# A Mamba-2 block with a mixture of experts on one core: the y products on half the weight columns at a time, and finer waits between the conv taps

## The chip, the cores and the metric

The kernel runs on one NeuronCore of a Trainium2 chip. Its engines are TensorE (PE in the profile; its weight loads are PEld), VectorE (DVE), ScalarE (ACT), GpSimd (POOL) and SyncE (SP), which issues transfers; they run side by side, each through its own list of instructions, and meet only at semaphores. The metric is the device time of one execution in microseconds, the median of three runs: 829.1 us (829.06 to 830.06).

## The reference

The input u is 2 sequences of 2048 tokens of 256 values. A Mamba-2 layer is computed for it, added to it and normalised; then each token goes through the one expert of eight (256 to 1024 to 256, GELU) that a router picks, the result times the router's probability is added, and normalised again. What matters here is the middle of the Mamba layer (cut):

```python
zxbcdt = u @ in_proj_w                                   # 256 -> 512 + 768 + 8
conv = sum((xp[:, i:i + L, :] * cw[i] for i in range(4))) + conv_bias   # 4 taps, 768 channels
xBC = conv * jax.nn.sigmoid(conv)
# x: 8 heads of 64; B, C: 128 states
Y_diag = jnp.einsum('bcln,bcsn,bhcls,bcshp->bclhp', C, B, Lmat, x)      # within a chunk
Y_off = jnp.einsum('bcln,bchpn,bhcl->bclhp', C, states, jnp.exp(A_cs))  # from the chunks before
y = Y_diag + Y_off + D_param * x
y = y * (z * jax.nn.sigmoid(z))
y = rms_norm(y) * norm_weight
return y @ out_proj_w
```

All is in fp32.

## The kernel before

It has three phases. In the first, the step sizes dt of all tokens are computed: per pair of chunks four transposes of u (line 526), a product with 8 weight columns (line 536) and transposes back with 8 weight rows (line 544).

The second is a software pipeline over 32 chunks of 128 tokens, 16 of each sequence in turn. Each engine's list is a sequence of steps t (`mamba_steps`: 8 written out, 22 more in a loop of two steps a round, and the last few written out), and in step t an engine works on several chunks at different stages: the projections and the convolution of chunk t, the decay and the scores of chunk t - 1, the y products of chunk t - 2, the norm of t - 3, the output projection of t - 4, the router's logits of t - 6. One step is called a turn below. The order within a turn is written out by hand; semaphores with running counts tie the engines together.

TensorE's turn, in its order: `channels` (line 595: the 768 channels, three tiles of 128 in each of banks 0 and 1, on 128 tokens and 3 of the chunk before), the sums for the decay of chunk t - 1 (line 665), transposes of x (674) and B (679), the scores (680), the z product (686), `u_and_x1` (577, 581: transposes into bank 0), `out_and_logits` (626, 636), `y_products` (648, 650), the transposes of y (700) and the state product (709). Two waits matter. Line 577 overwrites bank 0, so it waits until the first half of the taps, which read that bank, is done. `y_products` waits for the masked decay matrices em of its chunk and for xdt; for each of the 8 heads line 648 multiplies the head's em (128 source tokens by 128 target tokens, the weights) with xdt (128 tokens by 64), and the 8 results lie side by side in bank 5. Line 650 then writes the part of the earlier chunks to bank 6, and raises q_y.

VectorE's turn, in its order: `taps(t, par, 0)` (line 1002: the three earlier taps of the first three channel tiles), the mask of the scores (1012), the two products that make em (1018), `taps(t, par, 1)` for the other three tiles, xdt (1026), then y of chunk t - 2 from banks 6 and 5 (1035, 1047), with the residual and the norm of chunk t - 4 in between (1043, 1052, 1061), D times x and the gate (1056, 1065), the state (1070), the logits' copy (1074) and the normalised rows (1079). ScalarE makes the last tap with the bias (line 814) before VectorE adds the others in place.

The taps are rounds: round k = 0, 1, 2 goes over the three tiles m of a half, each an operation that adds bank * weight to cv in place. Each raises q_conv. Ahead of rounds 1 and 2 stands a wait for all taps so far:

```python
for k in range(HALO):
    if k:
        wait(dve, q_conv, CONV * c + CONV // 2 * n + BANK_TILES * k)
    for m in range(BANK_TILES * n, BANK_TILES * (n + 1)):
```

with HALO = 3, BANK_TILES = 3, CONV = 18.

The third phase routes the tokens and runs the experts on blocks of 128 tokens; nothing of it is changed.

Of the kernel before, what the change touches and what calls it, by code (L numbers as in the profile page):

```python
# [26 lines left out]
P = 128  # L27
NB, L, D = 2, 2048, 256
DI, NS, NH, HD = 512, 128, 8, 64
# [22 lines left out]
BANK_TILES = XT_TILES // 2  # L52
CONV = HALO * XT_TILES
# [20 lines left out]
def wait(eng, sem, n):  # L74

    if not isinstance(n, int) or n > 0:
        eng.wait_ge(sem, n)


def settled(eng, turns):  # L80


    eng.sem_inc(turns, 1)


def edge(eng, sem, c, n):


    if isinstance(c, int):
        wait(eng, sem, n)  # L90


def on(c):

    return not isinstance(c, int) or 0 <= c < NC
# [35 lines left out]
def build(nc, u, in_proj_w, conv_w, conv_b, dt_bias, a_log, d_param, norm_w, out_proj_w,  # L131
# [3 lines left out]
    with ctx:  # L135
# [16 lines left out]
        def carve(*shape):  # L152
            n = int(np.prod(shape))
            v = arena[:, at[0]:at[0] + n]
            at[0] += n
            if len(shape) == 2:
                v = v.rearrange("p (a b) -> p a b", a=shape[0])
            elif len(shape) == 3:
                v = v.rearrange("p (a b c) -> p a b c", a=shape[0], b=shape[1])
            return v  # L160
# [74 lines left out]
        xdt = [carve(NH, HD) for _ in range(2)]  # L235
# [22 lines left out]
        em = [carve(NH, P) for _ in range(2)]  # L258
# [18 lines left out]
        bank = [ctx.enter_context(nc.psum_tensor(f"bank{n}", [P, 512], F32)) for n in range(8)]  # L277

        def conv_in(m, at, n):

            lo = (m % BANK_TILES) * (HALO + P) + at
            return bank[m // BANK_TILES][:, lo:lo + n]

        def sem(name):
            return ctx.enter_context(nc.semaphore(name))
# [29 lines left out]
        q_conv, q_silx = sem("conv_steps"), sem("xs_ready")  # L315
# [26 lines left out]
        def heads(all_chunks, c, n=HD):  # L342

            return (all_chunks[:, bass.ds(c, 1), :].rearrange("p o h -> p (o h)").unsqueeze(2)
                    .broadcast_to([P, NH, n]))
# [169 lines left out]
        def _(pe):  # L515
# [47 lines left out]
            def turn(c, behind):  # L563

                return min(c + behind, NC) if isinstance(c, int) else c + behind
# [73 lines left out]
            def y_products(t, par):  # L639
                c, p = t - 2, par  # L640
                if on(c):


                    wait(pe, q_m, 2 * turn(c, 2))
                    wait(pe, q_xdt, c + 1)
                    edge(pe, q_yv, c, 4 * (c - 1) + 2)
                    for h in range(NH):
                        pe.matmul(bank[5][:, h * HD:(h + 1) * HD], em[p][:, h, :], xdt[p][:, h, :], start=True, stop=True)  # L648
                    wait(pe, q_s, c - 1)
                    pe.matmul(bank[6][:, :], xs[p][:, XD_TILES + 1, :], state[p].rearrange("p h d -> p (h d)"),  # L650
                              start=True, stop=True).then_inc(q_y, 1)

            def step(t, par):
# [3 lines left out]
                if on(c):  # L657
# [29 lines left out]
                    mm.then_inc(q_inz, 1)  # L687

                order = (u_and_x1, out_and_logits, y_products)
                for stage in order if on(t) else order[::-1][:2]:  # L690
                    stage(t, par)
# [30 lines left out]
            for g in range(NC // GT):  # L722
                pe.wait_ge(s_ohs, 2 * g + 2)
                pe.wait_ge(s_ohb, 2 * (g + 1))
                for c in range(GT * g, GT * g + GT):
                    mm = pe.matmul(bank[2][:, 0:values * COLS], oh_slot[g % 2][:, c % GT, :], oh_blk[:, :, c, :],
                                   start=(c == 0), stop=(c == NC - 1))
# [216 lines left out]
        def _(dve):  # L944


            n = [0]
# [46 lines left out]
            def step(t, par):  # L994
                def taps(c, p, n):

                    wait(dve, q_tap, 2 * c + n + 1)
                    for k in range(HALO):
                        if k:
                            wait(dve, q_conv, CONV * c + CONV // 2 * n + BANK_TILES * k)  # L1000
                        for m in range(BANK_TILES * n, BANK_TILES * (n + 1)):
                            dve.scalar_tensor_tensor(out=cv[p][:, m, :], in0=conv_in(m, k, P),  # L1002
                                                     scalar=cw_sb[:, m, k:k + 1], in1=cv[p][:, m, :], op0=ALU.mult,
                                                     op1=ALU.add).then_inc(q_conv, 1)

                if on(t):
                    taps(t, par, 0)
                c, p = t - 1, 1 - par
                if on(c):

                    wait(dve, q_bc, c + 1)
                    dve.tensor_tensor(cbm[p], bank[7][:, P:2 * P], masks[:, M_LE, :], ALU.mult).then_inc(q_cbm, 1)

                    wait(dve, q_y, c - 1)
                    wait(dve, q_cbm, c + 1)
                    for n in range(2):
                        wait(dve, q_exp, 2 * c + n + 1)
                        dve.tensor_tensor(em[p][:, 4 * n:4 * n + 4, :], bank[5 + n][:, :].rearrange("p (h l) -> p h l", h=4),  # L1018
                                          cbm[p].unsqueeze(1).broadcast_to([P, 4, P]), ALU.mult).then_inc(q_m, 1)
                if on(t):  # L1020
                    taps(t, par, 1)
                c, p = t - 1, 1 - par
                if on(c):

                    wait(dve, q_xte, c + 1)
                    dve.tensor_tensor(xdt[p], bank[4][:, :].rearrange("p (h d) -> p h d", h=NH), heads(dt_all, c),
                                      ALU.mult).then_inc(q_xdt, 1)

                c, r, p = t - 2, t - 4, par
                if on(c):  # L1030

                    wait(dve, q_y, c + 1)
                    wait(dve, q_yt, c - 1)
                    wait(dve, q_sq, c - 1)
                    dve.tensor_tensor(y[p], bank[6][:, :].rearrange("p (h d) -> p h d", h=NH), heads(e_all, c),
                                      ALU.mult).then_inc(q_yv, 1)
                if on(r):

                    wait(dve, q_op, r + 1)
                    wait(dve, q_lg, r - 1)  # L1040
                    wait(dve, q_rms, 2 * r + 2)
                    wait(dve, s_ures[p], 8 * (r - p) + 16)
                    dve.scalar_tensor_tensor(out=u_res[p], in0=bank[3][:, 0:D], scalar=rms[:, p:p + 1], in1=u_res[p],
                                             op0=ALU.mult, op1=ALU.add).then_inc(q_r, 1)
                if on(c):
                    wait(dve, q_yv, 4 * c + 1)
                    dve.tensor_tensor(y[p], bank[5][:, :].rearrange("p (h d) -> p h d", h=NH), y[p],
                                      ALU.add).then_inc(q_yv, 1)
                if on(r):

                    wait(dve, q_r, 3 * r + 1)
                    dve.bn_stats(bst[p], u_res[p]).then_inc(q_r, 1)
                if on(c):
                    wait(dve, q_yv, 4 * c + 2)
                    wait(dve, q_xd, c + 1)
                    dve.tensor_tensor(y[p], y[p], xD[p], ALU.add).then_inc(q_yv, 1)
                if on(r):
                    wait(dve, q_r, 3 * r + 2)
                    wait(dve, q_rstd, 2 * (r - 1))
                    settled(dve, s_dve_turns)  # L1060
                    dve.bn_aggr(mv[p], bst[p]).then_inc(q_r, 1)
                if on(c):
                    wait(dve, q_yv, 4 * c + 3)
                    wait(dve, q_silz, c + 1)
                    dve.tensor_tensor(y[p].rearrange("p h d -> p (h d)"), y[p].rearrange("p h d -> p (h d)"), zs[p],
                                      ALU.mult).then_inc(q_yv, 1)

                    wait(dve, q_st, c + 1)
                    wait(dve, q_sd, c + 1)
                    dve.tensor_tensor(state[p], bank[4][:, :].rearrange("p (h d) -> p h d", h=NH), sdec[p],  # L1070
                                      ALU.add).then_inc(q_s, 1)
                if on(t - 6):
                    wait(dve, q_lg, t - 5)
                    dve.tensor_copy(logits[:, bass.ds(t - 6, 1), :].rearrange("p o e -> p (o e)"), bank[3][:, D:D + NE]  # L1074
                                    ).then_inc(q_lge, 1)
                if on(r):

                    wait(dve, q_rstd, 2 * r + 2)
                    dve.tensor_scalar(u_res[p], u_res[p], mv[p][:, 0:1], rstd[:, p:p + 1], ALU.subtract,
                                      ALU.mult).then_inc(q_x1, 1)  # L1080
# [45 lines left out]
            blocks_i, start = tiny[:, 0, :], tiny[:, 1, :]  # L1126
# [127 lines left out]
```

## Time and profile before

| | |
|---|---|
| median of 3 runs | 829.1 us |
| the profiled execution | 829.43 us |
| its span, first to last instruction | 827.6 us |
| TensorE busy | 755.3 us (91%), 4712 matmuls |
| weight loads | 627.6 us (76%), 4712 |
| VectorE busy | 538.3 us (65%) |
| ScalarE busy | 443.9 us (54%) |
| GpSimd busy | 416.8 us (50%) |
| mean granted clock of TensorE | 0.955 |

Busy time is the sum of the times in which an instruction ran. Matmuls overlap: the row of a group gives the start of the first and the time to the end of the last, so n like instructions of duration d in a group that spans s start (s - d) / (n - 1) apart. An fp32 product is two matmuls with a weight load each, so 8 heads are x16. A form such as 128*64 after the tiles' names is rows by columns of the weights, 128x131 the shape that streams.

### The profile page before, as it was taken

Reading aid. Unit: us, or ns where it says so; the run is one execution under the profiler, and the core shown is the slowest. Engines: PE = TensorE matmul, PEld = TensorE weight load, DVE = VectorE, ACT = ScalarE, POOL = GpSimd, SP = SyncE. Lnnn points to the kernel's source line nnn. Section 1 sums busy time; section 2 is a strip of 40 time slices with the busy share of each in tenths; the row PEclk is TensorE's granted clock in tenths of the full one; section 3 lists DMA queues with packets and bytes.
Section 4 is the critical chain, followed back from the end, with each engine's and each line's share of the span. In section 5 each row is a group of like instructions: output and inputs, shape, how many; then the busy total and the mean of one; then the engine's idle time right before and its main releaser. Section 6 shows DMA issues by size and latency. Waiting matters only on the chain.

```text
span 827.6 us, 15998 instructions
## 1 busy us (share of the span) xinstructions
PE 755.3 (91%) x4712; PEld 627.6 (76%) x4712; DVE 538.3 (65%) x1418; ACT 443.9 (54%) x1065; POOL 416.8 (50%) x471
## 2 busy tenths in 40 slices
PE   6967999999999999999999843699999999999993
PEld 3555778777787877778777632599999999999993
DVE  0367999988989898898989739434444444444441
ACT  3447887877778777787777420133333333333330
POOL 0016667667576665756667413434444444444332
PEclk9979999999999999999999965599999999999997
DMA  5545610101101010000100072101101111111100
GB/s 145 180 157 185 212 34 26 40 20 38 32 25 37 20 38 27 30 32 25 38 25 20 26 280 102 39 26 39 32 31 36 40 38 39 39 34 27 39 8 1
DMA packets 35107, 46.83 MB, mean 57 GB/s; under 512 B 5133, under 2 KB 30225, under 8 KB 34930
## 3 DMA queue, kind: packets, MB, share of 16 engines
q1 hardware_dynamic: 20818, 20.12, 8.0%
q10 hardware_dynamic: 10496, 16.78, 5.8%
q0 software_dynamic: 3744, 9.31, 3.8%
q8 instruction: 27, 0.44, 0.2%
q14 instruction: 22, 0.18, 0.1%
HBM read 37.80 MB, written 9.31 MB: 57 GB/s over the span
## 4 chain that ended last, share of the span: by engine, by line
PE 52%; DVE 6%; issue 3%; ACTq 1%; POOL 1%; DMA 0%; DVEq 0%; ACT 0%; POOLq 0%
PE bank L755 17%; PE bank L767 16%; PE bank L626 3%; PE bank L648 3%; PE bank L595 2%; PE bank L650 2%; PE bank L686 2%; DVE arena L1002 1%; PE bank L744 1%; PE bank L636 1%; PE bank L709 1%; PE bank L665 1%; ACTq L851 1%; PE bank L577 1%; PE bank L700 1%
## 5 line engine op out<-in xcount | busy, mean ns | idle before, releaser
L1002 DVE SCALAR_TENSOR_TENSOR arena<-bank,arena 128x128 f32<-128x128 f32 x576 | 166.2, 345 | 12.3 <-ACT arena L814 6.5
L755 PE MATMUL bank<-arena 128*128 128x128 f32 x1248 | 148.0, 277 | 0.3 <-issue 0.3
L439 POOL TENSOR_TENSOR one_pass<-arena 128x1024 fp32r<-128x1024 f32 x64 | 120.1, 1898 | 50.4 <-DVE arena L989 50.4
L755 PEld LDWEIGHTS bank<-arena 128*128 128x128 f32 x1248 | 144.7, 194 | 0.7 <-issue 0.6
L767 PE MATMUL bank<-arena 128*128 x624 | 141.0, 379 | 0.0
L937 ACT ACTIVATE arena<-bank,arena 128x128 f32<-128x128 f32 x312 | 89.2, 369 | 84.8 <-PE bank L755 84.8
L767 PEld LDWEIGHTS bank<-arena 128*128 128x128 f32 x624 | 115.6, 190 | 14.1
L595 PEld LDWEIGHTS bank<-arena 128*128 128x128 f32 x768 | 93.8, 194 | 19.9 <-issue 13.9
L595 PE MATMUL bank<-arena 128*128 128x131 f32 x768 | 94.9, 280 | 4.9 <-DVE arena L1002 2.9
L1206 DVE TENSOR_TENSOR arena<-bank,arena 128x256 f32<-128x256 f32 x39 | 16.6, 425 | 117.2 <-PE bank L767 117.2
L429 POOL TENSOR_TENSOR arena<-arena 128x512 f32<-128x512 f32 x32 | 33.5, 1047 | 99.7 <-ACT arena L878 99.7
L929 ACT COPY arena<-bank 128x256 f32<-128x256 f32 x39 | 14.5, 373 | 124.5 <-PE bank L744 124.5
L505 POOL TENSOR_SCALAR arena<-arena 128x1 f32<-128x1 f32 x39 | 8.9, 229 | 137.3 <-DVE arena L1215 137.3
L814 ACT ACTIVATE arena<-bank,arena 128x128 f32<-128x128 f32 x192 | 70.3, 457 | 2.4 <-PE bank L595 2.3
L648 PE MATMUL bank<-arena 128*128 128x64 f32 x512 | 63.1, 276 | 1.3 <-DVE arena L1018 1.2
L626 PE MATMUL bank<-arena 128*128 128x256 f32 x256 | 61.8, 383 | 2.5 <-DVE arena L1074 2.1
L491 POOL DMA_INDIRECT arena<-x_rows,arena x39 | 57.9, 1486 | 11.2 <-issue 7.7
L648 PEld LDWEIGHTS bank<-arena 128*128 128x128 f32 x512 | 59.9, 192 | 2.7 <-DVE arena L1018 2.6
L686 PE MATMUL bank<-arena 128*128 128x512 f32 x128 | 60.3, 593 | 0.0
L905 ACT COPY arena<-bank 128x512 f32<-128x512 f32 x32 | 18.8, 587 | 74.5 <-PE bank L700 74.5
L1193 DVE COPY arena<-arena 128x2048 f32 x39 | 47.6, 1221 | 10.8 <-PE bank L755 9.7
L626 PEld LDWEIGHTS bank<-arena 128*128 128x128 f32 x256 | 46.5, 191 | 9.3 <-issue 3.3
(168 smaller groups left out, 1287.4 us busy)
## 6 DMA issues: line engine op xcount, KB each, us to landing
arena<-in_L_ffn_W ACTq DMA_DIRECT2D x16, 1024.0 KB, 7.6
arena<-in_L_attn_u SPq DMA_DIRECT2D x64, 128.0 KB, 2.1
arena<-in_L_attn_u SPq DMA_DIRECT2D x16, 256.0 KB, 2.8
x_rows<-arena SPq DMA_DIRECT2D x32, 128.0 KB, 1.7
arena<-in_L_attn_in_proj_w SPq DMA_DIRECT2D x1, 1280.0 KB, 6.7
arena<-in_L_ffn_b SPq DMA_DIRECT2D x1, 1024.0 KB, 10.0
arena<-x_rows,arena POOLq DMA_INDIRECT x39, 3.4
out<-arena POOLq DMA_INDIRECT x39, 2.5
```

The lines of the kernel that those rows point to most:

```text
L439: pool.tensor_tensor(ub[part], heads(values, c, P), masks[:, M_LE, :].unsqueeze(1) .broadcast_to([P, NH, P]), ALU.mult).then_inc(q_ub, 1)
L491: pool.indirect_dma_start(xg[c % ROWS], None, x1_rows[:, :], bass.IndirectOffsetOnAxis(ap=idx_i[:, c:c + 1], axis=0), bounds_check=limit_i ...
L595: mm = pe.matmul(conv_in(m, 0, HALO + P), w_in[:, k, lo:lo + P], uT[p][:, k, :], start=(k == 0), stop=(k == KD - 1))
L626: mm = pe.matmul(bank[3][:, 0:D], yT[:, k, :], w_out[:, k, :], start=(k == 0), stop=(k == KI - 1))
L648: pe.matmul(bank[5][:, h * HD:(h + 1) * HD], em[p][:, h, :], xdt[p][:, h, :], start=True, stop=True)
L686: mm = pe.matmul(bank[2][:, :], uT[p][:, k, HALO:], w_in[:, k, 0:DI], start=(k == 0), stop=(k == KD - 1))
L755: mm = pe.matmul(bank[(1, 6)[p] + m // 4][:, (m % 4) * P:(m % 4 + 1) * P], w1_cur[p][:, k, m * P:(m + 1) * P], xgT[p][:, k, :], start=(k = ...
L767: mm = pe.matmul(bank[3 + p][:, 0:D], hT[p][:, k, :], w2_sb[:, bass.ds(e, 1), k, :] .rearrange("p o d -> p (o d)"), start=(k == 0), stop=( ...
L814: mm = act.activation(cv[p][:, m, :], conv_in(m, HALO, P), ACT.Identity, bias=cb_sb[:, m:m + 1], scale=cw_sb[:, m, HALO:TAPS])
L937: mm = act.activation(hT[p][:, m, :], bank[(1, 6)[p] + n][:, (m % 4) * P:(m % 4 + 1) * P], ACT.Gelu, bias=b1_cur[p][:, m:m + 1])
L1002: dve.scalar_tensor_tensor(out=cv[p][:, m, :], in0=conv_in(m, k, P), scalar=cw_sb[:, m, k:k + 1], in1=cv[p][:, m, :], op0=ALU.mult, op1=AL ...
L1193: dve.tensor_copy(w1_cur[p].rearrange("p k f -> p (k f)"), w1_sb[:, bass.ds(e, 1), :, :] .rearrange("p o k f -> p (o k f)")).then_inc(g_cu ...
```

## The change

For each head, line 648's product becomes two: one for the target tokens 0 to 63 and one for 64 to 127. Each has 64 columns of em as weights and the same xdt as the moving operand, and writes its own 64 partitions of bank 5. What is computed is the same. 32 matmuls with 32 weight loads of 64 columns stand where 16 with 128 columns stood. Nothing is changed in the waits around them.

In `taps`, the wait stands within the loop over the tiles, ahead of each tap of rounds 1 and 2, and its count is that of the tap of the same tile in the round before, three taps earlier.

```diff
                     for h in range(NH):
-                        pe.matmul(bank[5][:, h * HD:(h + 1) * HD], em[p][:, h, :], xdt[p][:, h, :], start=True, stop=True)
+                        for lo in range(0, P, HD):
+                            pe.matmul(bank[5][lo:lo + HD, h * HD:(h + 1) * HD], em[p][:, h, lo:lo + HD], xdt[p][:, h, :],
+                                      start=True, stop=True)
                     wait(pe, q_s, c - 1)
...
                     for k in range(HALO):
-                        if k:
-                            wait(dve, q_conv, CONV * c + CONV // 2 * n + BANK_TILES * k)
                         for m in range(BANK_TILES * n, BANK_TILES * (n + 1)):
+                            if k:
+                                wait(dve, q_conv, CONV * c + CONV // 2 * n + BANK_TILES * (k - 1) + m % BANK_TILES + 1)
                             dve.scalar_tensor_tensor(out=cv[p][:, m, :], in0=conv_in(m, k, P),
```

## Rows read from the trace of the kernel before

**Rows 1.** Stretches of the span: each engine's busy us (instructions), granted clock, DMA share, GB/s.

```profile
76.00:162.00 86.00, 84.33 (x513) 65.31 (x511) 79.75 (x214) 67.55 (x141) 58.34 (x58) 1.00 0.26 82
162.00:436.00 274.00, 271.03 (x1662) 213.15 (x1663) 243.39 (x674) 207.75 (x442) 180.23 (x190) 1.00 0.10 30
```

**Rows 2.** Waits of VectorE (total, times, longest); idle before line 577; both 162 to 436 us.

```profile
DVE arena L1035 <- PE bank L650: 21.4, 21, 1.1
  issue: 20.3, 21
  DVE arena L1002: 1.8, 10
```

**Rows 3.** One turn in order: start, us, engine, line, operation, count, idle before it.

```profile
302.78 2.67 DVE L1002 SCALAR_TENSOR_TENSOR arena<-bank,arena 128x128 f32<-128x128 f32 x9
303.54 1.88 PE L686 MATMUL bank<-arena 128*128 128x512 f32 x4
305.59 0.43 PE L577 MATMUL bank<-arena 128*128 128x128 f32 x2 [0.17 <-DVE arena L1002]
...
307.09 2.67 DVE L1002 SCALAR_TENSOR_TENSOR arena<-bank,arena 128x128 f32<-128x128 f32 x9
308.18 1.98 PE L648 MATMUL bank<-arena 128*128 128x64 f32 x16
309.99 1.08 PE L650 MATMUL bank<-arena 128*128 128x512 f32 x2
311.38 0.69 DVE L1035 TENSOR_TENSOR arena<-bank,arena 128x512 f32<-128x512 f32 x1 [1.03 <-PE bank L650]
312.20 2.88 PE L595 MATMUL bank<-arena 128*128 128x131 f32 x24
...
315.81 2.67 DVE L1002 SCALAR_TENSOR_TENSOR arena<-bank,arena 128x128 f32<-128x128 f32 x9
316.62 1.88 PE L686 MATMUL bank<-arena 128*128 128x512 f32 x4
318.61 0.43 PE L577 MATMUL bank<-arena 128*128 128x128 f32 x2
```

**Rows 4.** The chain of waits around line 577: start, us, what.

```profile
304.86 0.61 DVE arena L1002 x2
305.47 0.12 issue
305.59 0.43 PE bank L577 x2
```

**Rows 5.** Matmuls of an earlier turn, as in rows 3.

```profile
121.92 1.88 PE L686 MATMUL bank<-arena 128*128 128x512 f32 x4
123.65 0.41 PE L577 MATMUL bank<-arena 128*128 128x128 f32 x2
```

**Rows 6.** Taps of one half turn in three narrow stretches, as in rows 3.

```profile
302.78 0.87 DVE L1002 SCALAR_TENSOR_TENSOR arena<-bank,arena 128x128 f32<-128x128 f32 x3
303.31 1.25 DVE L1002 SCALAR_TENSOR_TENSOR arena<-bank,arena 128x128 f32<-128x128 f32 x4
304.86 0.60 DVE L1002 SCALAR_TENSOR_TENSOR arena<-bank,arena 128x128 f32<-128x128 f32 x2
```

**Rows 7.** Weight loads of y in that turn; all by line (busy us, mean ns, idle).

```profile
308.15 1.87 PEld L648 LDWEIGHTS bank<-arena 128*128 128x128 f32 x16
L648 PEld LDWEIGHTS bank<-arena 128*128 128x128 f32 x336 | 39.2, 192 | 0.0
```

**Rows 8.** First phase, matmuls and loads of other forms in order, as in rows 3.

```profile
21.70 0.66 PE L526 MATMUL bank<-arena 128*128 128x128 f32 x4
22.29 1.03 PE L536 MATMUL bank<-arena 128*8 128x256 f32 x4
22.29 0.10 PEld L536 LDWEIGHTS bank<-arena 128*8 128x8 f32 x2 [0.17 <-issue]
23.25 0.61 PE L544 MATMUL bank<-arena 8*128 8x8 f32 x4
23.79 0.44 PE L526 MATMUL bank<-arena 128*128 128x128 f32 x2
```

## The prediction

> **What bounds the kernel now.** I read the busy time by stretch first, then the waits, then one turn in order of time, and last the short rows that price the parts.
>
> The span divides into a first phase (to 76 us), the loop over the 32 chunks (76 to some 450 us) and the experts. Only the loop holds what is changed. From 162 to 436 us TensorE is busy 271.0 of 274 us at a granted clock of 1.00, VectorE 243.4 [rows 1]. That TensorE is the busiest does not yet say that it alone sets the turn, so the waits: VectorE idles 21.4 us in 21 turns, 1.0 us each, at line 1035, where it waits for TensorE's y products; TensorE stands before its line 577, where the weight loads idle 20.3 us in 21 turns, with 1.8 us more put down to VectorE's taps of line 1002 [rows 2]. So each engine waits for the other once a turn.
>
> One turn shows the ring [rows 3]. From one tap group of line 1002 (302.78) to the same in the next turn (315.81) is 13.03 us. TensorE's four products of line 686 start at 303.54; the rows span 1.88 us, the last of the four lasts 0.59, so it starts at 304.83. One such product takes (1.88 - 0.59) / 3 = 0.43 us of stream, so line 577 could start at 305.26. It starts at 305.59, after the taps, which end at 302.78 + 2.67 = 305.45. TensorE loses 0.33 us there; in the turn after it, 316.62 + 1.29 + 0.43 = 318.34 against 318.61, 0.27. I take 0.30. The chain of waits goes the same way: taps, line 577, then TensorE's work to the next line 577 [rows 4]. The other side of the ring: line 650 ends, VectorE's line 1035 starts at 311.38 after 1.03 us idle, and VectorE then works through to the taps at 315.81 that release line 577 at 318.61.
>
> So in this stretch two things lie close together: the ring at 13.03 us a turn and TensorE's own work at 13.03 - 0.30 = 12.73. There are 22 such turns (some 160 to 436 us). In the turns before, TensorE does not stand there: the last of line 686 starts at 121.92 + 1.88 - 0.59 = 123.21, and 0.43 later, at 123.64, line 577 goes (123.65) [rows 5]. I count 9 turns in which TensorE's work alone counts: 31 in all, of 32 chunks.
>
> **The taps.** A half turn has 3 rounds of 3 taps. Three taps span 0.87 us, two 0.60, so within a round the next starts 0.60 - 0.34 = 0.26 us after the last. Four taps that take in one change of round span 1.25 us, so that step costs 1.25 - 0.87 = 0.38 [rows 6]. The difference, 0.12 us, is the wait of a whole round: the last tap of it has to end (0.34) before the next starts. After the change a tap waits for the one three places before it, which started 3 x 0.26 = 0.78 us earlier and ended 0.4 us ago. Both round changes become ordinary steps: 2 x 0.12 = 0.24 us a half turn, 0.25 with rounding. Each half gets 6 waits where it had 2, and in the loop each wait compares with a computed value. VectorE's sequencer has 0.26 us for each step and the operations at lines 1035 to 1079, nearly each with waits ahead of it, follow one another without a gap in the turn shown, so I cost these at nothing; if each held up its tap by 0.03 us, the gain of 0.25 would be gone. Behind a waiting tap stand the other taps and line 1012, and for these wait line 577 and, through em, the y products: this is the ring. Only the first half's 0.25 us counts in it. The second half (307.09 to 309.76) is followed by line 1026 and then 1.03 us of idle, so its 0.25 us turns into waiting.
>
> Ring after the taps alone: 13.03 - 0.25 = 12.78; TensorE 12.73. So what is late next is still the ring, by a hair. Worth 22 x 0.25 = 5.5 us.
>
> **The y products.** Eight heads give 16 pairs of weight load and matmul now (two passes of fp32 each), 32 after. The weight loads set their pace: 16 loads in 1.87 us, 0.192 the last, so (1.87 - 0.192) / 15 = 0.112 us each, while 64 streamed columns need half of the 0.11 us that the 131 columns of line 595 take (24 in 2.88 us). From the first y matmul (308.18) to the first of line 650 (309.99) is 1.81 us [rows 3, 7].
>
> No row has a load of 64 columns. One of 8 is there, in the first phase: two loads lie 0.10 - 0.09 = 0.01 us apart [rows 8]. Between 0.01 for 8 and 0.112 for 128 a straight line gives 0.057 for 64. Then 32 loads one after another take 32 x 0.057 = 1.82 us against 16 x 0.112 = 1.79: +0.03 us.
>
> Between forms of the weights TensorE shows a cost that the loop does not have now, where every load is 128 x 128. In the first phase the weights go 128*128, 128*8, 8*128 and back [rows 8]. The last of the four transposes starts at 22.36 - 0.27 = 22.09; 0.11 later would be 22.20, the first 128*8 starts at 22.29: 0.09 lost. The last of these starts at 23.32 - 0.38 = 22.94, its stream is (1.03 - 0.38) / 3 = 0.22, so 23.16 against 23.25: 0.09. From 8*128 back: 23.86 - 0.25 + 0.11 = 23.72 against 23.79, 0.07; and the second transposition follows the first after 0.17 (two span 0.44) in place of 0.11, since its weights were not loaded ahead: 0.13 in all. The y products with 64 columns would stand between two such changes in each turn: 0.12 going in (0.09, and a part of the first load uncovered) and 0.13 going out to line 650. 0.25 us a turn.
>
> Bounds of the y part, in us a turn against 1.81 now. Below: the two halves have separate columns and separate output partitions; if their loads and matmuls went side by side, a head would take 2 x 0.057, eight of them and one at the end 0.97, and with no cost of a change the part is 0.84 shorter. Above: no row has pairs closer together than 0.11 us for long; if a pair cannot be issued faster, 32 take 3.58 and with the changes the part is 1.79 + 0.25 = 2.04 longer. I take one after another with both changes: 0.03 + 0.25 = +0.28. It is nearest to the rows of loads: in every one the next load begins when the one before has put in its columns. The order of the code speaks for it too: lo changes only after both passes of one half, so each pass has its neighbour on its own half, and a load of the other half stands behind a matmul that has yet to start.
>
> The Trainium skill, TensorEngine Tiling (Array Packing), Key Properties, says that a change of tiling mode drains TensorE; the first phase agrees with 0.09 us. The same list says that different tiles can load and multiply in parallel; no row here shows two tiles in turns. The sum would be the 806 of the first rival if that held for the loads.
>
> **The sum.** In the 22 turns of the ring, TensorE's part of it (line 577 to 650) has the y products in it: 13.03 - 0.25 + 0.28 = 13.06, TensorE itself 12.73 + 0.28 = 13.01. So +0.03 x 22 = +0.7 us. In the 9 others the taps give nothing: +0.28 x 9 = +2.5. Together +3.2. The profiled execution took 829.43 us (span 827.6), which is 0.3 over the median of 829.1, so 832.6 for it and 832.3 in the median; I say 832.
>
> **Rivals.**
> Side by side (ends on the other side). The two halves of a head overlap, the part takes 0.97 + 0.25 = 1.22, 0.59 less than now. Ring 13.03 - 0.25 - 0.59 = 12.19, TensorE 12.14, VectorE's own work 13.03 - 1.03 - 0.50 = 11.50: no new bound. 22 x 0.84 + 9 x 0.59 = 23.8 us: 805.6, say 806. For it: nothing that the halves share but the rows of the array and the stream of em's and xdt's partitions. Against it: the order of passes, and that the matmuls' queue would have to look two loads ahead. It decides as soon as the part is less than 0.18 us longer than now (22 x 0.25 / 31).
> The Trainium skill, TensorE: Matmul & The Clock Gate, What overlaps and what doesn't, has loads overlap running matmuls only where the row groups differ; here line 595's loads overlap its own matmuls with the same rows, so the trace disagrees with it for whole loads.
> Half way (loads of alternate heads overlap now and then): 0.3 us shorter a turn net of the changes, 829.1 - 5.5 - 9.3 = 814.
> No cost of changing the form, one after another: +0.03 a turn. 22 x 0.22 - 9 x 0.03 = 4.6 faster, 824.5. Against it: all three kinds of change in the first phase cost something.
> Issue bound: 22 x (2.04 - 0.25) + 9 x 2.04 = 57.7 slower, 887. For it: the number of pairs per us doubles. Against it: the first and second matmul of a stage come within 0.03 us of each other in places.
> The taps' waits do not do what they say, as six waits a half cost what two rounds did: 31 x 0.28 = 8.7 slower, 838.
>
> **Chances.** One after another with changes 0.42, side by side 0.27, half way 0.08, no cost of changing 0.08, issue bound 0.06, taps without effect 0.06, else 0.03. What a measurement of this kernel can tell from no change is 0.2%, 1.7 us: 827.4 to 830.8. The likeliest case's own range is 828 to 836 (0.25 for the two changes may be 0.15 to 0.35); 0.10 of its 0.42 lies within 0.2%, the rest above. Faster: 0.27 + 0.08 + 0.08 and a little = 0.44; the same 0.12; slower 0.44. The range: 804 to 837 leaves out the issue bound, a part of the last case, and the lower part of side by side, together just under 2 in 10.
>
> **What would show it.** Nine taps of line 1002 should span 0.34 + 8 x 0.26 = 2.42 us in place of 2.67. Loads of the y products should be 0.057 us apart, 32 in a turn, all one after another; if side by side is right, two loads start within 0.02 us of each other and the part takes 1.2 us. The step from the last y matmul to the first of line 650 should be some 0.1 us longer than a plain step. Line 577 should stand some 0.05 us a turn, and line 1035 still wait for line 650, longer than now as VectorE has saved 0.5 us: 1.5 us. A turn of 12.2 us would make the forecast wrong on the faster side, one over 13.3 on the other.

## The result, and the profile after

The changed kernel takes 804.4 us (median of 4 runs, 804.2 to 808.5) against 829.5 us for the kernel before beside it: a ratio of 0.971, 95% interval 0.968 to 0.974. The forecast was 832, slower; the measured time is that of the first rival, side by side (806). It lies 0.4 us above the lower end of the stated range, and on the other side of no change. The granted clock of TensorE in the loop is 1.00 in both kernels, so the clock has no part in it.

The same turn as in [rows 3], in the changed kernel: start, us, engine, line, operation, count, idle before. Two lines were added at 648, so 648 is now 649, and each line behind it has a number two higher: 650 is 652, 686 is 688, 1002 is 1004, 1035 is 1037.

```profile
290.28 1.88 PE L688 MATMUL bank<-arena 128*128 128x512 f32 x4
292.21 0.43 PE L577 MATMUL bank<-arena 128*128 128x128 f32 x2
...
294.44 0.51 PE L636 MATMUL bank<-arena 128*128 128x8 f32 x4
294.87 1.01 PEld L649 LDWEIGHTS bank<-arena 128*64 128x64 f32 x32
294.87 1.15 PE L649 MATMUL bank<-arena 128*64 128x64 f32 x32
...
295.95 1.13 PE L652 MATMUL bank<-arena 128*128 128x512 f32 x2
297.39 0.69 DVE L1037 TENSOR_TENSOR arena<-bank,arena 128x512 f32<-128x512 f32 x1 [0.68 <-PE bank L652]
...
301.82 2.41 DVE L1004 SCALAR_TENSOR_TENSOR arena<-bank,arena 128x128 f32<-128x128 f32 x9
302.62 1.88 PE L688 MATMUL bank<-arena 128*128 128x512 f32 x4
304.36 0.43 PE L577 MATMUL bank<-arena 128*128 128x128 f32 x2
...
314.12 2.42 DVE L1004 SCALAR_TENSOR_TENSOR arena<-bank,arena 128x128 f32<-128x128 f32 x9 [0.22 <-issue]
316.67 0.43 PE L577 MATMUL bank<-arena 128*128 128x128 f32 x2
```

Twice as many y products (32 for 16) span 1.15 us where 16 spanned 1.98. From their first matmul to the first of the next line it is 295.95 - 294.87 = 1.08 us, for 1.81 before. Nine taps span 2.41 us for 2.67. Two turns take 316.67 - 292.21 = 24.46 us, 12.23 each, for 13.03.

Two narrow stretches show why the loads are so short in sum. Each is the weight loads of line 649 from the first on:

```profile
294.87 0.14 PEld L649 LDWEIGHTS bank<-arena 128*64 128x64 f32 x2
294.87 0.20 PEld L649 LDWEIGHTS bank<-arena 128*64 128x64 f32 x4
```

The median load lasts 0.138 us, the first ones 0.133. Two of them span 0.14: the second starts 0.007 us after the first. Four span 0.20, so the third and fourth start 0.055 and 0.062 after it. A load of 64 columns takes its half of the array 0.055 to 0.058 us, and the other half takes one at the same time.

The waits of the stretch from 160 to 414 us, for those in [rows 2] (total, times, longest), and the idle time before line 577:

```profile
DVE arena L1037 <- PE bank L652: 13.9, 21, 0.7
DVE arena L1004 <- issue: 2.5, 10, 0.5
...
  issue: 15.8, 20
  DVE arena L1004: 0.3, 1
```

VectorE waits 0.66 us a turn for TensorE where it waited 1.0 (13.9 over 21 turns). Line 577's loads idle 0.8 us a turn for 1.0; the stall of the matmuls behind it, reckoned as in the prediction, is 292.21 - (290.28 + 1.29 + 0.43) = 0.21 us in one turn and 304.36 - (302.62 + 1.72) = 0.02 in the next. The ring still sets the turn, TensorE's own work being 0.12 us less. VectorE now idles 0.22 us ahead of the first tap in every second turn, with no releaser. The kernel before idled there too, for 0.09 us (302.27 + 0.42 to the tap at 302.78), too short for a note of its own in a row:

```profile
302.27 0.42 DVE L1079 TENSOR_SCALAR arena<-arena 128x256 f32<-128x256 f32 x1
```

So the step ahead of that tap is 0.13 us longer.

Where the 25.2 us of the two profiled spans (827.6 and 802.4) come from: between the first of these turns and the last transposes of the loop (162.1 and 435.7 before, 157.3 and 414.3 after) lie 21 turns of 13.03 and 12.24 us, 16.6 us. The turns ahead of them give 4.8, what follows 3.8, with four more y parts in it.

### The profile page after: what moved, and what is told of

Read it like the earlier page. It is cut to its first block and busy times, and to the rows that moved or that the text cites. A ratio compares the mean times of both kernels' runs of the same rounds, so it can differ in the third digit from the quotient of the medians.

```text
span 802.4 us, 17198 instructions
## 1 busy us (share of the span) xinstructions
PE 731.7 (91%) x5224; PEld 603.4 (75%) x5224; DVE 526.7 (66%) x1418; ACT 444.0 (55%) x1065; POOL 419.4 (52%) x471
## 5 line engine op out<-in xcount | busy, mean ns | idle before, releaser
L1004 DVE SCALAR_TENSOR_TENSOR arena<-bank,arena 128x128 f32<-128x128 f32 x576 | 154.3, 343 | 9.1 <-ACT arena L816 6.5
L757 PEld LDWEIGHTS bank<-arena 128*128 128x128 f32 x1248 | 144.4, 194 | 0.7 <-issue 0.6
L769 PEld LDWEIGHTS bank<-arena 128*128 128x128 f32 x624 | 115.6, 190 | 14.1
L595 PEld LDWEIGHTS bank<-arena 128*128 128x128 f32 x768 | 93.5, 194 | 19.4 <-issue 13.9
L1208 DVE TENSOR_TENSOR arena<-bank,arena 128x256 f32<-128x256 f32 x39 | 16.6, 425 | 117.3 <-PE bank L769 117.3
L626 PEld LDWEIGHTS bank<-arena 128*128 128x128 f32 x256 | 46.1, 190 | 9.9 <-issue 3.5
L498 POOL DMA_INDIRECT out<-arena x39 | 40.7, 1043 | 17.7 <-issue 10.1
L1020 DVE TENSOR_TENSOR arena<-bank,arena 128x512 f32<-128x512 f32 x64 | 41.2, 686 | 6.4 <-DVE arena L1014 2.5
```

Source lines behind the costliest of these rows:

```text
L595: mm = pe.matmul(conv_in(m, 0, HALO + P), w_in[:, k, lo:lo + P], uT[p][:, k, :], start=(k == 0), stop=(k == KD - 1))
L626: mm = pe.matmul(bank[3][:, 0:D], yT[:, k, :], w_out[:, k, :], start=(k == 0), stop=(k == KI - 1))
L757: mm = pe.matmul(bank[(1, 6)[p] + m // 4][:, (m % 4) * P:(m % 4 + 1) * P], w1_cur[p][:, k, m * P:(m + 1) * P], xgT[p][:, k, :], start=(k = ...
L769: mm = pe.matmul(bank[3 + p][:, 0:D], hT[p][:, k, :], w2_sb[:, bass.ds(e, 1), k, :] .rearrange("p o d -> p (o d)"), start=(k == 0), stop=( ...
```

## The experiments

Eleven kernels were run. Each was timed beside the kernel before; the medians of that were 829.4 to 829.7 us throughout. The changed kernel was not run again beside them, and its four executions spread from 804.2 to 808.5 us, so differences to it of 1 or 2 us are not resolved by medians. Where such a difference matters, the 21 turns of the traces are compared: 273.6 us before, 257.1 in the changed kernel. The start of the loop moves from kernel to kernel: the fourth pair of line 577's transposes stands at 76.6 us in the changed kernel and at 79.0 in the one with logits in halves, with the same code ahead of it.

**The taps alone.** The diff's second part without its first.

> The finer waits between the taps alone; the y products as before. Theory (each half turn loses 0.25 us of VectorE, 22 turns are set by the ring through line 577): the ring falls from 13.03 to some 12.80 us, TensorE's own work is 12.73, so 22 x 0.23 = 5 us faster, 824.5. If the step ahead of the loop's first tap, which the changed kernel shows 0.13 us longer in every second turn, comes with these waits, 12.85 and 825.5. Rival (the waits only shift VectorE's idle time to line 1037): within 0.5 us of before.

Measured: 822.4 us, ratio 0.992 (0.991 to 0.994), so 7.2 us faster. In the trace two turns take 301.34 - 275.68 = 25.66 us, 12.83 each: 0.20 less, within 0.02 of 0.25 - 0.065 (half of the 0.13 us, which comes every second turn).

```profile
275.68 0.43 PE L577 MATMUL bank<-arena 128*128 128x128 f32 x2
...
285.89 2.41 DVE L1002 SCALAR_TENSOR_TENSOR arena<-bank,arena 128x128 f32<-128x128 f32 x9
288.44 0.43 PE L577 MATMUL bank<-arena 128*128 128x128 f32 x2
294.07 0.69 DVE L1035 TENSOR_TENSOR arena<-bank,arena 128x512 f32<-128x512 f32 x1 [1.26 <-PE bank L650]
298.80 2.42 DVE L1002 SCALAR_TENSOR_TENSOR arena<-bank,arena 128x128 f32<-128x128 f32 x9 [0.22 <-issue]
301.34 0.43 PE L577 MATMUL bank<-arena 128*128 128x128 f32 x2
```

Nine taps span 2.41 and 2.42 us, and the saved time of the second half turns up as VectorE's longer wait at line 1035 (1.26 for 1.03). The 0.22 us ahead of the first tap is here too, without halved products: it comes with the finer waits. The 21 turns give 3.9 us (269.7 for 273.6) of the 7.9 by which this profiled span, 819.7, is the shorter. The rest lies where I had counted nothing: the turns before reach line 577 2.3 us earlier (159.8 for 162.1) and some 1.7 us come behind the loop, where kernels with the same code behind the loop differ by about 1 (392.6 us from the loop's last transposes to the end with halves far apart, 391.3 on one half only).

**The y products alone.** The diff's first part without its second.

> The y products in halves alone; the taps' waits as before. Theory (the two halves load and multiply side by side, the stretch from the first y matmul to line 1037's operation is 0.61 us shorter): ring 13.03 - 0.61 = 12.42, 22 x 0.61 + 9 x 0.65 = 19.3 us faster, 810. Rival (the y products give all of the gain, the taps none): 804.4, as the changed kernel.

Measured: 812.3 us, ratio 0.980 (0.978 to 0.981), 17.3 us faster.

```profile
284.58 0.43 PE L577 MATMUL bank<-arena 128*128 128x128 f32 x2
...
294.21 2.67 DVE L1004 SCALAR_TENSOR_TENSOR arena<-bank,arena 128x128 f32<-128x128 f32 x9
297.02 0.43 PE L577 MATMUL bank<-arena 128*128 128x128 f32 x2 [0.17 <-DVE arena L1004]
...
309.43 0.43 PE L577 MATMUL bank<-arena 128*128 128x128 f32 x2
```

The turn is 12.44 and 12.41 us, as 13.03 - 0.61 gives. The idle time ahead of the first tap is 0.11 us in every second turn, near the 0.09 of before and not 0.22, as expected if that comes with the finer waits. The whole is 2 us short of the 19.3 expected: outside the 21 turns the trace gives 4.2 us, where 9 x 0.65 had been counted. The two parts sum to 24.5 us, the whole change gives 25.1: they add, as two terms of one ring do.

**Halves far apart.**

```diff
-for h in range(NH):
-    for lo in range(0, P, HD):
+for lo in range(0, P, HD):
+    for h in range(NH):
```

> The changed kernel with the two loops over the y products exchanged: all eight heads of target tokens 0 to 63, then all eight of 64 to 127. Theory A (each half of the array takes its own work from a queue that looks only a few instructions ahead): the halves are too far apart to overlap, 32 pairs one after another at 0.057 us, y part 1.8 us in place of 0.93, 31 x 0.85 = 26 us slower than the changed kernel, 830. Theory B (a half takes its instructions from far ahead): still side by side, 804.

Measured: 828.2 us, ratio 0.999 (0.998 to 1.001). Nothing of the gain of the y products is left; against the taps alone (822.4 us) this order costs 5.8 us.

```profile
295.71 1.90 PE L649 MATMUL bank<-arena 128*64 128x64 f32 x32
295.71 1.76 PEld L649 LDWEIGHTS bank<-arena 128*64 128x64 f32 x32
```

The same 32 pairs on the same two halves span 1.90 us. The loads, (1.76 - 0.138) / 0.058, take 28 steps where 32 in a row have 31. So all run one after another save three at the join. Theory B, a reach far ahead, has fallen. The forecast of theory A holds; that a queue is the reason is not shown.

**One half only.** Both products of a head into partitions 0 to 63 (`bank[5][0:HD, ...]`).

> The changed kernel, but both products of a head write partitions 0 to 63 of bank 5, so that all 32 pairs use the same half of the array; the results of target tokens 64 to 127 are left out (the second product overwrites the first). Theory (the gain is two halves side by side; one 64-column load costs 0.057 us): 32 x 0.057 = 1.8 us for the y part, 830 in all. Rival (the gain is a cheaper load of 64 columns, whichever half): y part 0.93 us, 804.

Measured: 832.3 us, ratio 1.004 (1.003 to 1.005), slower than before.

```profile
280.52 0.43 PE L577 MATMUL bank<-arena 128*128 128x128 f32 x2
...
296.26 2.08 PE L649 MATMUL bank<-arena 128*64 128x64 f32 x32
296.26 1.94 PEld L649 LDWEIGHTS bank<-arena 128*64 128x64 f32 x32
298.27 1.13 PE L652 MATMUL bank<-arena 128*128 128x512 f32 x2
...
306.83 0.43 PE L577 MATMUL bank<-arena 128*128 128x128 f32 x2
```

(1.94 - 0.138) / 31 = 0.058 us from load to load, the 0.057 of the straight line in the prediction. This kernel is what the forecast described: loads one after another, both changes of form, the taps' gain; and it takes the time forecast, 832. The price of the y part was near: the turn is (306.83 - 280.52) / 2 = 13.16 us, 0.33 over the kernel with the taps alone, for 0.28 forecast. That the totals agree so closely is in part luck. The turn was to be 13.06, and the 21 turns take 276.4 us, 2.8 more than before; the stretches outside them, forecast 2.5 us longer, came out 0.9 shorter.

Both products of a head write the same place here, which could itself keep them apart. With halves far apart no two products share a place, and the loads of one half lie the same 0.058 us apart. What no run separates is the half of the array's columns from the half of the bank's partitions: the kernels change both together.

**Two heads of a half at a time.** The order (0, h), (0, h + 1), (64, h), (64, h + 1).

> The changed kernel with the y products in the order: two heads for target tokens 0 to 63, then the same two for 64 to 127, and so on. With all of one half first, only the last product of the one (two passes) ran beside the first of the other. Theory (a half may run one product ahead of the other's): each group hides one of four products, save that the next group's first can hide the last one too; 16 products in 8 or 9 slots of 0.116 us if every neighbour pair of unlike halves overlaps, y part 1.0 us; rival (only a strict alternation overlaps): 12 slots or more, 1.4 us.

Measured: 805.9 us, one execution.

```profile
296.18 1.20 PE L649 MATMUL bank<-arena 128*64 128x64 f32 x32
```

1.20 - 0.22 (the last matmul) = 0.98 us, 17 steps of 0.058 where strict alternation takes 16: almost all still overlaps. A half may run one product ahead of the other. Together with the kernel of halves far apart this bounds the reach: there the other half's first three passes ran beside the last three of this half's sixteen, and not earlier.

**Quarters.** `range(0, P, 32)`, four products of 32 weight columns a head.

> The changed kernel with the y products in quarters: four products of 32 weight columns a head, 64 pairs a turn. Theory (quarters run side by side too, but each still streams 64 columns, 0.056 us, and four starts 0.007 us apart fit in that): y part 0.93 us as with halves, 804. Rival A (the load sets the pace, 32 columns cost half of 64): 0.5 us, 31 x 0.4 = 13 us faster, 791. Rival B (64 pairs cannot be issued that fast): y part over 1.2 us, 813 or more.

Measured: 805.7 us, ratio 0.973 (0.971 to 0.974): as with halves.

```profile
294.47 1.11 PE L649 MATMUL bank<-arena 128*32 128x64 f32 x64
```

64 pairs span 1.11 us, 32 spanned 1.15. Each quarter still streams 64 columns, 16 times, and that is the floor now: (1.11 - 0.22) / 16 = 0.056 us, what 64 columns need. Rival A, a pace set by the loads, has fallen; a pair can be issued at least every 0.014 us, so rival B too.

**The logits in halves.** The same cut for line 636, whose weights are 128 columns and whose stream is 8.

> The changed kernel with the router's logits (weights 128 columns, 8 columns stream) in halves of 64 weight columns as well. Theory: each half takes 4 passes of 0.058 us beside the other, 0.23 in place of 0.45 us, and no change of form stands between them and the y products any more, only one ahead of them; 0.2 us a turn, in the ring and in TensorE's own work: 31 x 0.2 = 6 us faster, 798. Rival (the logits stand in the shadow of another wait): 804.

Measured: 802.2 us, ratio 0.969 (0.967 to 0.970), some 2 us below the changed kernel and not 6. Two turns take 292.87 - 268.64 = 24.23 us, 12.12 each, 0.11 less.

```profile
268.64 0.43 PE L577 MATMUL bank<-arena 128*128 128x128 f32 x2
...
292.87 0.43 PE L577 MATMUL bank<-arena 128*128 128x128 f32 x2
...
295.19 0.41 PE L637 MATMUL bank<-arena 128*64 128x8 f32 x8
295.44 1.13 PE L651 MATMUL bank<-arena 128*64 128x64 f32 x32
```

From the first logits' matmul to the first y product it is 0.25 us for 0.43, but the first now starts after the change of form (295.19 for 295.09, as the last of line 626 would allow), which takes 0.1 back that I had not counted.

**The output product ahead of the transposes.** TensorE's order becomes 626, 577, 581, 636.

> The changed kernel with line 626's output product moved ahead of line 577's transposes in TensorE's turn, so that 1.7 us of work lies before the wait for the first taps. Theory (the ring through line 577 sets the turn at 12.24 us, TensorE's own work is 12.12): the stall there, 0.23 and 0.02 us in alternate turns, goes; 22 x 0.12 = 2.6 us faster, 801.7. Rival (what comes later in its place, the uT copies and line 595, costs as much): 804 or slower.

Measured: 802.1 us, ratio 0.968 (0.966 to 0.969). The stall goes: line 577 follows line 626 with no idle time in any of the 20 turns, and the turn is 293.26 - 281.21 = 12.05 us.

```profile
279.48 1.89 PE L626 MATMUL bank<-arena 128*128 128x256 f32 x8
281.21 0.38 PE L577 MATMUL bank<-arena 128*128 128x128 f32 x2
...
291.52 1.90 PE L626 MATMUL bank<-arena 128*128 128x256 f32 x8
293.26 0.38 PE L577 MATMUL bank<-arena 128*128 128x128 f32 x2
```

**VectorE's loop over four turns.**

> The changed kernel with VectorE's loop over four turns a round in place of two. Theory (the loop's branch delays the first tap of every second turn by 0.22 us, where it was 0.09 with the coarse waits): it comes half as often, 5 x 0.2 = 1 us faster, 803.4. Rival (the delay belongs to the taps' waits and not to the branch): no change.

Measured: 803.0 us (802.9 to 803.2), ratio 0.969 (0.967 to 0.971): 1.4 below the changed kernel's median, in the forecast direction, but too little for the medians to resolve. The trace is clearer. VectorE's waits of 160 to 414 us, for 2.5 us in 10 waits of this kind in the changed kernel:

```profile
DVE arena L1016 <- issue: 0.2, 1, 0.2
```

The idle time ahead of the first tap comes only in every fourth turn, and there it is 0.09 to 0.15 us; in the turns between, also those where it had stood, there is none. So it belongs to the start of a round of the loop, and the rival has fallen. Why it is 0.22 us with finer waits in a loop of two turns and 0.09 in a loop of four stays open. The 21 turns take 254.3 us, 2.8 less than in the changed kernel: 12.11 each, which is TensorE's own work (12.12).

**Logits in halves and the new order.**

> The changed kernel with the logits in halves and line 626 ahead of line 577. Theory (with line 626 moved TensorE's own work sets the turn, 12.05 us, and the logits in halves take another 0.1 off it): 31 x 0.1 = 3 us below 802.1, 799. Rival (another ring follows closely): 802.

Measured: 799.9 us, ratio 0.964 (0.962 to 0.965). The 21 turns take 251.2 us, 11.96 each, 0.11 less than with the new order alone (253.4 us), as expected.

**The same with VectorE's longer loop.**

> The same with VectorE's loop over four turns a round. Theory (TensorE sets the turn now, VectorE waits 0.5 us a turn at line 1037): no change from the kernel without it, 799. Rival (the branch's delay is still in the ring): 1.4 us faster.

Measured: 798.0 us (796.1 to 801.4), ratio 0.962 (0.960 to 0.965). It is the fastest of all by its median, 31.7 us under the kernel before and 6 under the changed one. Its interval overlaps that of the kernel without the longer loop, so what the loop adds to the time is open. In the 21 turns it adds nothing (251.7 us for 251.2), as the theory has it.

## Why the prediction was wrong

The step that failed is the choice within the bounds of the y part: "I take one after another with both changes: 0.03 + 0.25 = +0.28." The part got 0.61 us shorter (1.81 - 1.08 = 0.73 from its first matmul to the next line's, less 0.07 at its entry and 0.05 in line 652's matmuls). Two reasons were given for the choice, and the runs answer both. The first was that in every row the next load begins when the one before is in; all those rows have one form and one place in the array, and the kernel on one half shows that this stays so there (0.058 us a load, 832 us), and only there. The second was the order of the code, both passes of one half before the other's. The first four loads of the changed kernel start at 0, 0.007, 0.055 and 0.062 us: the other half's first pass does not stand behind this half's second. The kernel with two heads at a time shows the same for whole products, four passes of one half standing ahead of the other's in the code. A row that priced a resource was taken for a row that says how many of the resource there are.

The Trainium skill, TensorEngine Tiling (Array Packing), Key Properties, says that different tiles can load and multiply in parallel. I had given the result of it 0.27 because no row of before had two tiles; by that rule, the trace of after agrees: 32 pairs in 16 steps, starts 0.007 us apart. TensorE: Matmul & The Clock Gate, What overlaps and what doesn't, in the Trainium skill, gives the overlap of loads with running matmuls to different row groups alone. Here all rows are used by both halves and they overlap, so the measurement decides against that limit.

The other terms, one by one:
- The taps: nine in 2.42 us was forecast, 2.41 and 2.42 came. The gain in the ring was 0.25 us as said, but the extra waits were costed at nothing: the step ahead of the loop's first tap is 0.13 us longer in every second turn, 0.065 a turn. That is a second term that failed, though a small one; the ring lost 0.80 us (13.03 to 12.23) = 0.25 + 0.61 - 0.06.
- The taps outside the 22 turns: nothing was forecast, the kernel with taps alone got 2.3 us before them and up to 1.7 behind. So the taps counted in turns that the prediction gave to TensorE's own work alone.
- The loads: 0.057 us for 64 columns forecast, 0.058 measured.
- The changes of form: 0.25 us forecast. Going in, the last of line 636 starts at 294.44 + 0.51 - 0.26 = 294.69 and the first y product 0.18 later, for 0.11 before; going out, the last y product starts at 294.87 + 1.15 - 0.22 = 295.80 and line 652 0.15 later for 0.11, and its two matmuls span 1.13 for 1.08. Together 0.07 + 0.04 + 0.05 = 0.16.
- What is late next: the ring stayed the bound, by 0.12 us over TensorE's own work, and VectorE did not become one. Its wait for line 650 was to grow to 1.5 us; it shrank to 0.66, since the turn shrank by 0.80 us and VectorE's work in it by less than 0.5.
- The first rival's sum: 0.59 us for the y part and 0.84 for the turn, 806 in all (829.4 - 23.8 is the sum for the profiled execution; from the median of 829.1 it is 805.3). The part gave 0.61, the turn 0.80, the total 804.4. Within the total two errors offset each other: 21 turns gave 16.6 us where 18.5 had been counted for 22, and all outside them 8.6 where 5.3 had been.

## What to carry to other kernels

Here the weights of a product had more columns (128) than its stream (64), and the loads set its pace. Cutting the weights into halves of 64 columns that write different partitions nearly halved the time of that part, when the two halves took turns after every product or every two; grouped eight and eight, all of the gain was lost. In a kernel of your own, look for such products. The cut paid down to the stream's length and no further (quarters gave nothing), and each entry and exit of the other form cost some 0.1 us, so such products are best put next to each other. And where two engines wait for each other once a turn, add up the ring: its terms, once measured, summed here to 0.01 us, and moving 1.7 us of other work ahead of the wait opened it.

## What was not expected of the hardware

- Two halves of 64 columns take loads and matmuls at the same time, 0.007 us apart, with all 128 rows in use, and fp32's second pass of one half does not hold back the first of the other (1.15 us for 32 pairs; 2.08 on one half).
- The reach is short: with eight products of one half ahead of eight of the other, only three passes of each overlapped (1.90 us); with two and two nearly all did (1.20 us). What sets the reach is not shown.
- 64 pairs of load and matmul ran in 1.11 us, 0.014 us a pair over 32 columns each, with no sign of a limit of issue.
- Three waits instead of one ahead of the taps of a round cost nothing within the row of taps (0.26 us a step as before), but 0.13 us at the start of each round of the two-turn loop; with four turns a round the idle time there was down to 0.09 us again.
